# A Newton-Schulz scan with the gram-times-gram matmul ahead of the base terms, and its A term and trace computed elsewhere

### What is the reference?

```python
def _newton_schulz(G):
    a, b, c = (3.4445, -4.775, 2.0315)
    X = G.T / (jnp.linalg.norm(G) + 1e-07)
    for _ in range(NS_STEPS):        # NS_STEPS = 1
        A = X @ X.T
        Bm = b * A + c * (A @ A)
        X = a * X + Bm @ X
    return X.T

def step(carry, inp):
    S, m = carry
    xi, ki, qi, di = inp
    eps = di / (1.0 + di * jnp.sum(ki * ki, axis=-1, keepdims=True))
    err = jnp.einsum('bdn,bn->bd', S, ki) - xi
    grad = (eps * err)[..., None] * ki[:, None, :]
    m = BETA * m + grad
    S = S - ALPHA * jax.vmap(_newton_schulz)(m)
    y = jnp.einsum('bdn,bn->bd', S, qi)
    return ((S, m), y)
```

### What does the change do?

The m rows (key times momentum, for the trace) go to another bank and are computed behind the error matmuls of the step that uses them; one ScalarE operation joins the two parts of the trace, so that one column is summed by TensorE rather than two. The A term, which was a VectorE reduction of the gram with a key row and a ScalarE scaling, becomes a second accumulating matmul with the same weights `k_bd` and a scaled identity. The x rows move to the middle of the odd step, the eps rows to the even step. Gram times gram stands ahead of the base terms.

```diff
+            def mk_rows(k_t, m_old):
                 for c in range(C):
-                    mm(e_bank[32 * c:32 * c + 2 * B, P + half * P:2 * P + half * P], k_t, m_old[:, c, :], start=False, stop=False,
-                       skip_group_check=True)
+                    last = mm(y1_bank[32 * c:32 * c + 2 * B, P:2 * P], k_t, m_old[:, c, :], start=True, stop=True)
+                last.then_inc(mk_ready, 1)
...
                     last.then_inc(err_ready, 1)
+                    mk_rows(next_rows(1 - par, 2 * B), m_old)
...
-                    pe.wait_ge(mg_ready, t + 1)
-                    pe.wait_ge(gsq_ready, t + 1)
-                    mm(y1_bank[:, 0:2], block_ones[:, :], mg_gg, start=True, stop=True).then_inc(gg_ready, 1)
+                    pe.wait_ge(nrm_ready, t + 1)
+                    mm(y1_bank[:, 0:1], block_ones[:, :], nrm, start=True, stop=True).then_inc(gg_ready, 1)
+
+                    if par == 1:
+                        pe.wait_ge(yt_ready, i + 1)
+                        x_rows()
+
+                    early = 3 - par
                     pe.wait_ge(pbd_ready, LEAD + t)
                     pe.wait_ge(sb_ready, LEAD + t)
-                    s_update(m_old, (0, 1, 2))
+                    s_update(m_old, range(early))
...
-                    s_update(m_old, (3,)).then_inc(s_ready, 1)
-
-                    pe.wait_ge(trace_ready, t + 1)
+                    s_update(m_old, range(early, C)).then_inc(s_ready, 1)
+
+                    flat_k = k_bd[:, :, :].rearrange("p n b -> p (n b)")
+                    pe.wait_ge(ebn_ready, t + 1)
                     pe.wait_ge(kbd_ready, t + 1)
+                    mm(y1_bank[:, N:2 * N], flat_k, eye_bn[:, :], start=True, stop=False)
                     pe.wait_ge(gram_ready, t + 1)
-                    mm(y1_bank[:, N:2 * N], k_bd[:, :, :].rearrange("p n b -> p (n b)"), gram[:, :],
-                       start=True, stop=True).then_inc(y1_ready, 1)
-
+                    mm(y1_bank[:, N:2 * N], flat_k, gram[:, :], start=False, stop=True).then_inc(y1_ready, 1)
+
+                    if par == 0:
+                        pe.wait_ge(pair_ready, i + 2)
+                        eps_rows()
                     pe.wait_ge(mb_ready, t + 1)
-                    if par == 1:
-                        pe.wait_ge(pair_ready, i + 2)
-                        pe.wait_ge(yt_ready, i + 1)
-                        pair_rows()
-                    pe.wait_ge(sb_ready, LEAD + t + 1)
-                    base_terms(next_rows(par, ROWS))
-                    mg_rows(next_rows(par, 2 * B), m_t[par], 1 - par)
-
                     pe.wait_ge(bd_ready, t + 1)
                     mm(up_bank[:, 2 * N:3 * N], gram_bd[:, :, :].rearrange("p n b -> p (n b)"), gram[:, :],
                        start=True, stop=True).then_inc(gram2_ready, 1)
+
+                    pe.wait_ge(sb_ready, LEAD + t + 1)
+                    base_terms(next_rows(par, ROWS))
...
# VectorE
-                v.tensor_tensor_reduce(junk_g[:, :], e_bank[:, P + par * P:2 * P + par * P], g_row[:, :], 1.0, 0.0,
+                dve.wait_ge(mk_ready, t + 1)
+                dve.wait_ge(now_ready, t + 1)
+                v.tensor_tensor_reduce(junk_g[:, :], y1_bank[:, P:2 * P], g_row[:, :], now[par][:, F_TWICE], 0.0,
                                        ALU.mult, ALU.add, mg_col).then_inc(mg_ready, 1)
...
-                v.tensor_tensor_reduce(junk2[:, :], gram[:, :], now[par][:, F_NEXT], NS_B, a_first,
-                                       ALU.mult, ALU.add, a_col).then_inc(a_ready, 1)
...
# ScalarE
+                act.wait_ge(mg_ready, t + 1)
                 act.wait_ge(now_ready, t + 1)
+                a(nrm, gg_col, ACT.Identity, scale=rec_t[:, F_KK], bias=mg_col).then_inc(nrm_ready, 1)
                 a(gg_row[:, :], rec_t[:, F_ROW], ACT.Copy, scale=gg_col).then_inc(ggrow_ready, 1)
                 act.wait_ge(gg_ready, t + 1)
-                a(trace1, bank[6][:, 0:1], ACT.Identity, scale=rec_t[:, F_TWICE], bias=trace).then_inc(trace1_ready, 1)
-                act.wait_ge(trace1_ready, t + 1)
-                a(trace, bank[6][:, 1:2], ACT.Relu, scale=rec_t[:, F_KK], bias=trace1).then_inc(trace_ready, 1)
+                a(trace, bank[6][:, 0:1], ACT.Relu, bias=trace).then_inc(trace_ready, 1)
...
-                a(a_first, rec_t[:, F_KA], ACT.Copy, scale=n2).then_inc(afirst_ready, 1)
+                a(eye_bn[:, :], eye_bc[:, :], ACT.Copy, scale=n2).then_inc(ebn_ready, 1)
+                if par == 1:
+                    move_eps(i + 1)
                 copy_s(t)
-                act.wait_ge(a_ready, t + 1)
-                a(first, a_col, ACT.Copy, scale=n2).then_inc(first_ready, 1)
...
# GpSimd
-                pool.wait_ge(err_ready, t + 1)
+                pool.wait_ge(mk_ready, t + 1)
                 next_record(1 - par, t + 1)
...
+                pt(ka4, n4, now[par][:, F_KA], ALU.mult).then_inc(ka4_ready, 1)
```

More of the change, by code:

```diff
@@ L116, in field @@
             return slice(at_rec[0] - n, at_rec[0])
-        F_KQ, F_COL, F_ROW, F_NEXT = field(ROWS), field(1), field(N), field(N)
+        F_KQ, F_COL, F_ROW = field(ROWS), field(1), field(N)
         F_TINY, F_KA, F_KK, F_TWICE = field(1), field(1), field(1), field(1)
         REC = at_rec[0]
+        rec_at = t_at[0]
         rec = table(L + 1, REC)
@@ L153, in decoder_kernel @@
         eye_n = sb("eye_n", [P, N])
+        eye_bc = sb("eye_bc", [P, N])
+        eye_bn = sb("eye_bn", [P, N])
         u_eye = sb("u_eye", [P, N])
@@ L162, in decoder_kernel @@
         junk = sb("junk", [P, N])
-        junk2 = sb("junk2", [P, N])
         cols = sb("cols", [P, 20])
[L165 to L168, removed]
+        (mg_col, gg_col, nrm, u_col, trace, root, n2, ka4, y2_col, n1, n4, n5, r5, dummy) = (
+            cols[:, i:i + 1] for i in range(14))
         at = [0]
@@ L228, in decoder_kernel @@
         assert at[0] <= L * BN
-        rec_flat = rec[:, :, :].rearrange("p t f -> p (t f)")
+        rec_flat = tables[:, rec_at:]
         k_t = [rec_flat[:, i * 4 * S2:(i + 1) * 4 * S2].rearrange("p (g s) -> p g s", g=4) for i in range(2)]
@@ L290, in decoder_kernel @@
         base_ready, err_ready, g_ready = sem("base_ready"), sem("err_ready"), sem("g_ready")
-        mg_ready, gsq_ready, gs_ready, gg_ready, ggrow_ready = (
-            sem("mg_ready"), sem("gsq_ready"), sem("gs_ready"), sem("gg_ready"), sem("ggrow_ready"))
+        mk_ready, mg_ready, gsq_ready, nrm_ready, gs_ready, gg_ready, ggrow_ready = (
+            sem("mk_ready"), sem("mg_ready"), sem("gsq_ready"), sem("nrm_ready"), sem("gs_ready"), sem("gg_ready"),
+            sem("ggrow_ready"))
         u_ready, eye_ready, mb_ready, ur_ready = sem("u_ready"), sem("eye_ready"), sem("mb_ready"), sem("ur_ready")
-        trace1_ready, trace_ready, root_ready, n2_ready = (
-            sem("trace1_ready"), sem("trace_ready"), sem("root_ready"), sem("n2_ready"))
-        afirst_ready, a_ready, first_ready = sem("afirst_ready"), sem("a_ready"), sem("first_ready")
+        trace_ready, root_ready, n2_ready = sem("trace_ready"), sem("root_ready"), sem("n2_ready")
+        ebn_ready, ka4_ready = sem("ebn_ready"), sem("ka4_ready")
         rowu_ready, gramu_ready, gram_ready, bd_ready = (
@@ L481, in _ @@
             e_bank, up_bank, y1_bank, st_bank = bank[4], bank[5], bank[6], bank[7]
-            eps_bank = bank[0][:, P:2 * P]
             flat_p = p_bd[:, :, :].rearrange("p n b -> p (n b)")
@@ L487, in next_rows, with eps_rows, x_rows @@
                 return now_all[par][:, 0:n] if par == 0 else now_all[par][:, B:B + n]
-            def pair_rows():
+            def eps_rows(fresh=False):
                 for c in range(C):
-                    mm(eps_bank[32 * c:32 * c + ROWS, :], eps_in[:, c, :], ident[:, :], start=True, stop=True)
+                    mm(e_bank[32 * c:32 * c + ROWS, P:2 * P], eps_in[:, c, :], ident[:, :], start=fresh, stop=fresh,
+                       skip_group_check=True)
+            def x_rows():
                 for c in range(C):
@@ L502, in base_terms @@
                 last.then_inc(base_ready, 1)
-            def mg_rows(k_t, m_old, half):
+            def mk_rows(k_t, m_old):
                 for c in range(C):
-                    mm(e_bank[32 * c:32 * c + 2 * B, P + half * P:2 * P + half * P], k_t, m_old[:, c, :], start=False, stop=False,
-                       skip_group_check=True)
+                    last = mm(y1_bank[32 * c:32 * c + 2 * B, P:2 * P], k_t, m_old[:, c, :], start=True, stop=True)
+                last.then_inc(mk_ready, 1)
             def s_update(m_old, cs):
@@ L522, in _ @@
             mm(st_bank[:, :], flat_p, zeros, start=True, stop=False, skip_group_check=True)
-            mm(e_bank[:, :], flat_p, zeros, start=True, stop=True, skip_group_check=True)
+            mm(y1_bank[:, :], flat_p, zeros, start=True, stop=True)
             pe.wait_ge(pair_ready, 1)
-            pair_rows()
+            eps_rows(fresh=True)
+            x_rows()
```

(43 more changed lines are left out.)

### What does the profiler show before the change?

The page is one execution under the profiler, slowest core; times in us unless marked ns, Lnnn a source line. Parts: engine busy times, 40 slices in busy tenths (PEclk is TensorE's granted clock), DMA queues, the critical chain, the costliest instruction groups (busy, mean ns, idle before and its releaser), DMA issues.

```text
span 1325.3 us, 28012 instructions
## 1 busy us (share of the span) xinstructions
PE 1154.4 (87%) x8768; PEld 845.0 (64%) x8768; DVE 718.2 (54%) x2414; ACT 556.5 (42%) x1612; POOL 423.9 (32%) x1543
## 2 busy tenths in 40 slices
PE   4868999988989988889889898988999999889993
PEld 2327677766777767767767676765666666655552
DVE  6495555555555556555655656544566556442224
ACT  1155454545555445545544545421444444431221
POOL 0004444444444444444444444420111111120112
PEclk9885565656566556656655656579999999879997
DMA  4005000000000000000000000005000000510112
GB/s 118 1 0 170 0 0 0 0 1 0 0 0 0 0 1 0 0 0 0 0 1 0 0 0 0 0 1 208 18 19 18 17 17 5 216 46 16 36 44 71
DMA packets 15917, 34.02 MB, mean 26 GB/s; under 512 B 6945, under 2 KB 10913, under 8 KB 14689
## 3 DMA queue, kind: packets, MB, share of 16 engines
q1 hardware_dynamic: 13760, 28.04, 6.3%
q0 software_dynamic: 2112, 5.51, 1.3%
HBM read 29.87 MB, written 5.51 MB: 27 GB/s over the span
## 4 chain that ended last, share of the span: by engine, by line
PE 80%; DVE 7%; ACT 5%; issue 4%; DMA 2%; POOL 1%; POOLq 0%; DVEq 0%; SPq 0%; ACTq 0%
PE bank L511 16%; PE spread_banks L602 6%; PE spread_banks L540 6%; PE bank L534 4%; PE bank L500 4%; PE bank L546 4%; PE bank L573 4%; PE bank L586 3%; PE bank L506 3%; DVE g_row L962 3%; PE spread_banks L491 2%; ACT s_b L1289 2%; PE spread_banks L773 2%; PE spread_banks L740 2%; PE bank L798 2%
## 5 line engine op out<-in xcount | busy, mean ns | idle before, releaser
L511 PE MATMUL bank<-outer,p_bd 128*128 128x128 f32 x448 | 134.5, 456 | 0.0
L1496 POOL TENSOR_TENSOR p_bd<-q_now,mask_b 128x128 f32<-128x128 f32 x112 | 45.4, 406 | 271.7 <-ACT q_now L1315 271.7
L540 PE MATMUL spread_banks<-g_row,block_ones 32*128 32x128 f32 x896 | 80.5, 443 | 58.5 <-DVE g_row L962 58.5
L511 PE MATMUL bank<-m_b,p_bd 128*128 128x128 f32 x456 | 117.1, 401 | 1.1 <-POOL p_bd L1496 1.1
L540 PEld LDWEIGHTS spread_banks<-g_row,block_ones 32*128 32x128 f32 x896 | 50.5, 267 | 105.3 <-DVE g_row L962 105.3
L1062 DVE TENSOR_REDUCE arena<-spread_banks 112x1 f32<-112x375 f32 x128 | 70.0, 547 | 79.3 <-PE spread_banks L602 78.6
L602 PE MATMUL spread_banks<-tables,arena 128*112 128x375 f32 x256 | 104.6, 492 | 9.3 <-ACT arena L1351 7.1
L511 PEld LDWEIGHTS bank<-outer,p_bd 128*128 128x128 f32 x448 | 109.0, 333 | 0.0
L1315 ACT ACTIVATE q_now<-q_one,cols 128x16 f32<-128x16 f32 x112 | 34.4, 307 | 159.5 <-DVE q_one L1002 159.5
L1513 POOL TENSOR_TENSOR arena<-tables,small 128x448 f32<-128x448 f32 x32 | 29.8, 932 | 218.0 <-PE spread_banks L602 177.3
L1351 ACT ACTIVATE arena<-spread_banks,arena 112x375 f32<-112x375 f32 x128 | 73.2, 579 | 60.9 <-DVE arena L1062 60.7
(11 more groups left out here) (269 smaller groups left out, 2651.9 us busy)
## 6 DMA issues: line engine op xcount, KB each, us to landing
tables<-in_w_r SPq DMA_DIRECT2D x8, 1536.0 KB, 12.2
arena<-in_ctx_t SPq DMA_DIRECT2D x8, 375.0 KB, 3.2
rows_dram<-in_c_zero SPq DMA_DIRECT2D x1, 1792.0 KB, 8.1
arena<-rows_dram POOLq DMA_DIRECT2D x14, 128.0 KB, 2.3
out_dram<-w_out POOLq DMA_DIRECT2D x14, 128.0 KB, 2.0
arena<-in_w_shared SPq DMA_DIRECT2D x1, 1536.0 KB, 6.6
mask_i<-in_mask SPq DMA_DIRECT2D x8, 187.5 KB, 3.5
arena<-in_xt SPq DMA_DIRECT2D x1, 896.0 KB, 4.8
```

Source lines behind the costliest of these rows:

```text
L511: last = mm(st_bank[:, c * P:(c + 1) * P], flat_p, m_old[:, c, :], start=False, stop=False, skip_group_check=True)
L540: last = mm(bank[c][:, 0:P], block_ones[32 * c:32 * c + ROWS, :], g_row[32 * c:32 * c + ROWS, :], start=True, stop=True)
L1496: pt(p_bd[:, :, :], spread(q_now[:, :], 2, B), mask_b[:, :, :], ALU.mult).then_inc(pbd_ready, 1)
```

### How long did it take before?

| | |
|---|---|
| median of 3 runs | 1329.2 us (1328.63 to 1332.77) |
| profiled execution, its time | 1326.91 us |
| its span | 1325.3 us |
| TensorE matmul busy | 1154.4 us, 87% of the span |
| chain that ended last, share of TensorE | 80% |
| idle time of TensorE before L540, all steps | 58.5 us, ended by VectorE's g_row (L962) |
| granted TensorE clock, 210 to 310 us / 610 to 710 us | 0.57 / 0.59 |
| granted TensorE clock, 410.92 to 414.56 us / 421.84 to 425.48 us | 0.50 / 1.00 |

### What happened to the run time?

Change in run time: +2.6%.

The changed kernel takes 1362.35 us (1361.15 to 1369.51), the kernel before beside it 1328.91 us: ratio 1.026, 95% interval 1.022 to 1.031. It is slower by 33 us, above the predicted range.

The account below looks back on a forecast made before the run. TensorE was taken to bound the 112-step scan: about 3 us from shorter pairs, effectively nothing, and likeliest 30 us from more full-clock stretches, giving 1297 us, range 1240 to 1337.

Parts of the forecast that it names:

- The m rows move into the wait before the gradient spread at no cost: TensorE, each step: the m rows, half of 1.01 us, move into a wait of about 0.5 us a step, costing nothing.
- the waits of TensorE go: Scan: m rows fill the wait before the gradient spread, 58.5 us in all; other work removes the 0.29 us s_b wait.
- At the lower clock the sum is about nothing: Two halves of a pair, first gram product to error matmul: 5.34 us before, 5.28 after; 3 us saved in all.
- The two matmuls of the first gram product: Each step: a second gram matmul is added at about 0.5 us, the two counted as 1.0 us per half pair.
- The added waits: TensorE, each pair: waits added by the change, 0.16 us; a ScalarE operation before the trace matmul was put at about 0.1.
- The terms that are named: Each half pair: two gram matmuls 1.0 us, gram times gram 0.54, base terms 0.43, x rows and eps rows 0.58 each.
- On the full clock the change gives 0.2 us a step: Full-clock steps of 4.91 us, ended by the wait for the last column and s_b: 0.2 us a step expected.
- TensorE's idle share falls from a tenth to a few per cent: Scan at the lower clock: TensorE's idle share falls from about a tenth to a few per cent, bringing more full-clock stretches.
- a quarter of the scan instead of 15%: Full-clock share of the scan: mean step falls from about 6.8 to 6.4 us, 40 us over 112 steps, 30 likeliest.
- The way to a slower time: Second gram matmul and later trace stay on the path, about 0.2 us a step, without a clock rise; chance of slower 0.19.

### Why was the prediction wrong?

The main cause of the slower time is the clock of TensorE. The scan, from the first to the last writing of the gradient row `g_row`, took 768.0 us before and 806.8 us after the change. Before, 118.7 us of it ran at the full clock, in 23 stretches; after the change the whole scan runs at 0.50, the lower of the two levels. What that costs follows from the pairs of steps at the lower clock, of which a scan has 55.5. A pair took 14.57 us before, and three table loads of ScalarE add some 8 us to a scan (2.7 to 2.9 us each in the changed kernel), so at the lower clock throughout the old scan would have taken 817 us. It took 768, so the full clock gave 49 us. The change lost these 49 us and gained 10 by a pair of 14.39 us; 39 us more is what the scan shows.

Point by point:

- *The m rows move into the wait before the gradient spread at no cost, and the waits of TensorE go.* Right in the main. Idle time before the gradient spread fell from 58.5 to 5.4 us, before the base terms from 14.0 to 0.8. Against it, the idle time before the trace sum rose from 10.5 to 29.5 us.
- *At the lower clock the sum is about nothing: between the first gram product and the next error matmul 5.28 us a pair instead of 5.34.* Right in kind; the pair became 0.19 us shorter. Two of the terms were off in opposite directions. The two matmuls of the first gram product, priced at 0.5 us each, take 0.28 and 0.43 us in the odd step and 0.28 and 0.52 in the even one. The added waits, priced at 0.16 us a pair, cost 0.52: from the gradient spread to the trace sum it takes 1.00 us where it took 0.74, in each of the two steps. (The terms that are named add up to 3.94 us for the two halves, not 3.96, which changes nothing.)
- *On the full clock the change gives 0.2 us a step.* This cannot be read: no step of the changed kernel ran at the full clock.
- *TensorE's idle share falls from a tenth to a few per cent, so there will be more full-clock stretches: a quarter of the scan instead of 15%, worth 30 to 40 us.* This step failed. The idle share did fall, TensorE being busy for 772 of 807 us where it was 684 of 768, and the full clock went away altogether. Busy share was the wrong thing to read. In the trace before, the clock rose in one place only, 23 times out of 23: behind S update, eps rows, x rows and base terms, whose matmuls stream 128 columns each, in one run. The change moves x rows and eps rows apart, takes the m rows out and puts two more matmuls of 16 columns between S update and base terms. The price was loose as well: 6.8 to 6.4 us over 112 steps is 45 us, not 40, and from 7.08 and 4.91 us a step a quarter instead of 15% is worth about 30.
- *The way to a slower time: the added work stays on the path at 0.2 us a step and the clock does not rise, near 1350 us.* The time was not far off, but the mechanism was wrong: the pair at the lower clock got shorter, not longer. What was left out is that the clock had something to lose, 49 us.

The experiments bear this out. With the eps rows alone put back beside the x rows, the same work in another order, 14 full-clock stretches came back and the kernel took 1331.35 us, 31 less than the changed kernel; half of that was the clock, half a pair shortened to 14.11 us. With four spare matmuls added behind the x rows, 11 stretches appeared and the kernel took 1379.95 us; with the same spare matmuls in the even step there were none and it took 1399.54 us. The scan was 27 us longer there: 13 us of that are the clock, the other 14 the longer pair. Gram times gram in front of the base terms, done alone in the old kernel, adds no work and shortens the pair by 0.46 us, yet it cut the full-clock time from 118.7 to 23.9 us and made the kernel 1.0% slower (1341.42 us). With gram times gram alone put back behind the base terms in the changed kernel no stretch came back, and it took 1381.04 us: that one move is not all that keeps the clock down.

The page "TensorE: Matmul & The Clock Gate" of the Trainium skill, in Part 1, has it that "the default state is throttled, and activity releases the throttle". The trace agrees as far as the rises come behind the longest run of matmuls with 128 columns; it does not agree if activity is taken for the busy share of the profile, which was 96% at 0.50. The page "Trainium Kernel Development and Optimization" of the Trainium skill, in the section "Performance Expectations", calls matmul busy time "a bad metric for how close a kernel is to roofline, because matmuls are pipelined". Here that time rose by 88 us in the scan while the scan got 38.8 us slower, so it was a bad measure here too; that pipelining is the reason, no run here shows.

Open: why only some of the 56 runs are followed by a rise, and which of the groups in a run count for how much. How much of the loss comes from the second matmul of the first gram product, which stands in the run, and how much from the m rows, which left it, was not tried by itself.

### What carries over to other kernels?

In a kernel that TensorE bounds and whose granted clock is mixed, first find where the clock rises and what ran just before, and count the full-clock time as something that a new order can lose. Here taking idle time away did not raise the clock: the idle time before the gradient spread fell from 58.5 to 5.4 us, and the full-clock time from 118.7 us to none. Keeping the groups of matmuls that stream 128 columns side by side did raise it, and side by side they also cost less at the lower clock: a group took 0.42 us instead of 0.59. Compare orders by both numbers: the length of a step at the lower clock, and the full-clock time.

### What was not expected of the hardware?

The clock of TensorE stayed at 0.50 for 807 us on end with matmuls in flight 96% of the time. Adding 0.43 us of matmuls to a pair of steps, behind the x rows, made the full clock appear, 37.5 us of it. And a group of four matmuls whose weights have 32 columns held TensorE at the lower clock for 0.42 us next to another of its shape, but for 0.59 us in front of a matmul with weights of 128 columns.
